# A bound on the index of each indirect gather in a DLRM forward pass

### What is the reference?

```python
h = jax.nn.relu(dense_x @ bw1 + bb1)                 # 13 -> 256
x_bottom = jax.nn.relu(h @ bw2 + bb2)                # 256 -> 128
sparse_embs = emb_tables[field_idx, sparse_x]        # tables (26, 12500, 128)
combined = jnp.concatenate([x_bottom[:, None, :], sparse_embs], axis=1)
interactions = jnp.einsum('bfd,bgd->bfg', combined, combined)
x_int = interactions[:, rows, cols]                  # upper triangle, 351 pairs
x_final = jnp.concatenate([x_bottom, x_int], axis=-1)
t = jax.nn.relu(x_final @ tw1 + tb1)
t = jax.nn.relu(t @ tw2 + tb2)
return jax.nn.sigmoid(t @ tw3 + tb3)
```

### What was edited?

Each of the 416 indirect gathers is given an upper bound for its indices, the last row of the flattened table (26 x 12500 - 1 = 324999), and the flag that says what happens to an index over the bound is set to skip the row silently and not to report an error. Before, no bound was given and the flag had its default. The row numbers are clamped by VectorE as before, so none is over the bound and no row is skipped.

```diff
                 for k in range(GATHERS):
                     nc.gpsimd.indirect_dma_start(
                         gathered[:, par, k, :], None, table,
-                        bass.IndirectOffsetOnAxis(rows[:, par, k:k + 1], 0)).then_inc(s_gather[par][k], 16)
+                        bass.IndirectOffsetOnAxis(rows[:, par, k:k + 1], 0),
+                        bounds_check=FIELDS * VOCAB - 1, oob_is_err=False).then_inc(s_gather[par][k], 16)
```

### Where does the old version spend its time?

One profiled execution on the slowest core, in us unless ns is written; L12 is line 12 of the kernel. 1 busy time (PEld: TensorE's weight loads), 2 busy tenths in 40 slices (PEclk: granted clock), 3 DMA queues, 4 the chain that ended last, 5 costly groups with the idle time before them and its releaser, 6 DMA issues.

```text
span 538.1 us, 8632 instructions
## 1 busy us (share of the span) xinstructions
PE 395.5 (73%) x1888; PEld 314.8 (58%) x1888; DVE 286.8 (53%) x1459; ACT 324.8 (60%) x1621; POOL 394.1 (73%) x422
## 2 busy tenths in 40 slices
PE   2767668686777876778776787767867777696875
PEld 1656556574656665557654675546656665475755
DVE  2354755546474454655547464454754547555464
ACT  1464866647676565765647666465765647656484
POOL 6777777777777777777777777777777777777770
PEclk9975868566685756857577576765768556675656
DMA  3212121111211221222121212211112112111120
GB/s 111 53 52 54 54 56 51 53 54 54 52 51 54 54 53 50 54 54 53 49 54 54 53 49 54 54 54 49 53 54 54 50 52 54 54 51 51 54 55 1
DMA packets 13928, 28.44 MB, mean 53 GB/s; under 512 B 6863, under 2 KB 7120, under 8 KB 13905
## 3 DMA queue, kind: packets, MB, share of 16 engines
q0 software_dynamic: 13312, 27.29, 19.1%
q1 hardware_dynamic: 606, 1.04, 0.7%
HBM read 28.29 MB, written 0.01 MB: 53 GB/s over the span
## 4 chain that ended last, share of the span: by engine, by line
POOL 66%; issue 29%; PE 1%; ACT 1%; DMA 1%; POOLq 1%; DVE 0%
POOL gathered L200 66%; DMA gathered<-in_emb,rows 1%; ACT dots L224 1%; PE top_bank L417 1%; PE p_bank L403 0%; POOLq L206 0%; POOLq L70 0%; PE t_bank L384 0%; DVE dots L343 0%; DVE vecs L341 0%; POOLq L198 0%; POOLq L195 0%; PE top_bank L425 0%; PE top_bank L430 0%; DVE top L303 0%
## 5 line engine op out<-in xcount | busy, mean ns | idle before, releaser
L200 POOL DMA_INDIRECT gathered<-in_emb,rows x416 | 393.5, 946 | 128.6 <-issue 126.5
L316 DVE COPY dots<-p_bank 26x28 f32<-26x28 f32 (+3 forms) x1280 | 240.4, 188 | 139.5 <-PE p_bank L403 121.7
L224 ACT COPY dots<-p_bank 26x28 f32<-26x28 f32 (+3 forms) x1280 | 242.5, 189 | 62.8 <-PE p_bank L403 47.1
L384 PE MATMUL t_bank<-ident,gathered 128*128 128x128 f32 x416 | 150.2, 396 | 133.0 <-DMA gathered<-in_emb,rows 131.5
L403 PE MATMUL p_bank<-vecs 128*128 128x104 f32 x1024 | 193.4, 353 | 1.1 <-ACT vecs L216 1.1
L384 PEld LDWEIGHTS t_bank<-ident,gathered 128*128 128x128 f32 x416 | 74.1, 186 | 196.9 <-DMA gathered<-in_emb,rows 189.6
L403 PEld LDWEIGHTS p_bank<-vecs 128*128 128x128 f32 x1024 | 176.3, 261 | 10.3 <-issue 6.1
L216 ACT COPY vecs<-t_bank 128x494 f32<-128x494 f32 (+4 forms) x323 | 76.9, 303 | 142.2 <-PE t_bank L384 140.9
L417 PE MATMUL top_bank<-dots,tw_pair 128*128 128x128 f32 x224 | 49.5, 412 | 1.4 <-ACT dots L224 1.4
L417 PEld LDWEIGHTS top_bank<-dots,tw_pair 128*128 128x128 f32 x224 | 48.6, 326 | 1.7 <-DVE dots L316 1.7
L303 DVE TENSOR_SCALAR top<-top_bank,square_sb 128x128 f32<-128x128 f32 x16 | 5.6, 350 | 74.0 <-PE top_bank L417 74.0
(11 more groups left out here) (17 smaller groups left out, 31.8 us busy)
## 6 DMA issues: line engine op xcount, KB each, us to landing
gathered<-in_emb,rows POOLq DMA_INDIRECT x416, 2.5
tw_pair<-in_pair_weights SPq DMA_DIRECT2D x1, 448.0 KB, 4.4
square_sb<-in_square SPq DMA_DIRECT2D x1, 227.5 KB, 3.1
index_sb<-in_index SPq DMA_DIRECT2D x1, 195.0 KB, 3.1
first_sb<-in_first SPq DMA_DIRECT2D x1, 117.0 KB
index_sb<-in_index SPq DMA_DIRECT2D x1, 19.5 KB, 1.6
probabilities<-prob SPq DMA_DIRECT2D x1, 7.5 KB
probabilities<-prob SPq DMA_DIRECT2D x1, 0.5 KB
```

The costliest lines, as they stand in the source:

```text
L200: nc.gpsimd.indirect_dma_start(gathered[:, par, k, :], None, table, bass.IndirectOffsetOnAxis(rows[:, par, k:k + 1], 0)).then_inc(s_gather ...
L224: last = nc.scalar.copy(to, at)
L316: last = nc.vector.tensor_copy(to, at)
L384: last = nc.tensor.transpose(t_bank[c % 2][:, (k - k0) * P:(k - k0 + 1) * P], gathered[:, par, k, :], ident[:])
```

### What were the times without the change?

| what | value |
|---|---|
| median of 3 runs | 539.38 us (539.38 to 539.88) |
| profiled execution, its own time | 540.06 us |
| its span in the profile | 538.1 us |
| busy POOL | 394.1 us (73%) |
| busy PE, TensorE matmul | 395.5 us (73%) |
| busy PEld, TensorE weight load | 314.8 us (58%) |
| busy ScalarE (ACT) | 324.8 us (60%) |
| busy VectorE (DVE) | 286.8 us (53%) |
| granted TensorE clock, mean | 0.673 of full speed |
| HBM read | 28.29 MB, 53 GB/s |

### What was expected?

The prediction took the kernel to be bound by GpSimd alone, through its 416 gathers. It added 416 x 0.019 = 8 us for index comparisons and nothing for hidden register writes, forecasting 547 us, range 531 to 583.

### What happened to the run time?

Slower: a run takes 4.2% more time than it did.

The kernel with the bound takes 562.1 us (561.71 to 562.58, 4 runs) against 539.61 us for the kernel before, timed beside it: 22.5 us more, a ratio of 1.0417 with a 95% interval of 1.0399 to 1.0435.

What follows compares the result with a forecast made beforehand.

Steps and rivals of the forecast that it cites:

- the direction: Whole kernel: slower by over 0.2%, chance 0.51; within 0.2% had 0.27, faster by over 0.2% had 0.22.
- GpSimd sets the end, and a cost per gather passes to it 416 times: GpSimd's gathers, one each 1.25 us: they alone bound the kernel, so any change to one gather reaches the end 416 times.
- a register write would be needed and be hidden: Ahead of each gather: the bound may need a register set, hidden because the sequencer runs ahead; no cost.
- the added work is 2% of the engine's 945 ns: GpSimd's work on each gather: a comparison adds 0.15 ns an index, about 19 ns a gather, 8 us in all.
- nothing would move if a default comparison were made anyway: GpSimd's work on each gather: if indices are already compared against a default, no change; within 0.2% had chance 0.27.
- a branch for each index would cost 39 us: GpSimd's work on each gather: skipping by a branch per index, descriptors closed up behind, costs 10% of 945 ns, 39 us.
- the form which doesn't report is the shorter path and could win 12 us: GpSimd's work on each gather: 3% less, 28 ns, gives 12 us back, 528 us; faster by over 0.2% had chance 0.22.

### Why the direction was right and the size wrong

The measured outcome is 22.5 us slower (562.1 against 539.61 us, ratio 1.0417), and its main cause is that GpSimd's own work for one indirect gather of 128 indices grows with a bound, from a median of 945 to 997 ns; the interval between gathers grew by 50.4 ns, 415 times, 20.9 us. The engine's own work is where it grew: the idle gap of 0.30 us ahead of each gather stayed. With the bound held in a register written once, so that the 416 register writes were gone, the kernel still took 561.52 us at 997 ns a gather. With the skip flag set and no bound, a gather stayed at 945 ns.

**That GpSimd sets the end, and a cost per gather passes to it 416 times: right.** The gaps between gathers stayed at 0.30 us, the spans differ by 22.2 us, and 20.9 of them are the longer interval; the rest is 0.6 us ahead of the first gather and 0.7 us behind the last, where TensorE's closing matmuls ran at a lower granted clock (0.50 against 0.95). TensorE passed it on as waiting: its idle time that ended with a gather's landing rose from 131.5 to 150.5 us.

**That a register write would be needed and be hidden: right for all but the first gather.** The trace has 416 writes of 29 ns. The last of them is at 528.2 us and the gather it belongs to starts at 544.1, (544.1 - 528.2) / 1.301 = 12 intervals later. That is the most that the sequencer is ahead: once the lead has built up in the first blocks, it falls to about 7 intervals, 8.7 us at the least, at the first gathers of a block and is back at 12 by its tenth, which hides a write of 29 ns at each of them. The first gather has nothing to hide behind: it started at 4.20 us with its own write and at 3.57 us where one write stood ahead of all, 0.6 us. This was left out of the sum.

**That the added work is 2% of the engine's 945 ns, 19 ns a gather and 8 us in all: this is the step that failed.** The direction was right and the term was mis-sized. It measured 50.4 ns, 5.3% of 945, and 20.9 us. The reasoning behind it was a division, 945 ns by 128 indices, 7.4 ns an index, and a comparison as a small part of that. The 945 ns are not spent on indices: with 64 indices in each gather and no bound, a gather took 903 ns, so an index is worth 0.66 ns and, if the cost is a straight line through the two sizes, about 861 ns don't depend on the number. With the bound the 64-index gather took 942 ns, and its interval grew by 39.2 ns where that of a 128-index gather grew by 50.4. On such a line the bound's cost is about half fixed (28 ns) and half by index (22 ns at 128). What was missed is the part that doesn't go by the index, which the division had no place for. That the per-index part, 0.175 ns, is close to the 0.15 ns that was guessed for all of it is a coincidence: the guess was 2% of 7.4 ns, and an index doesn't cost 7.4 ns. The right direction was in part luck too, as nothing in the trace before said that a comparison would be added; it had a chance of 0.51.

**That nothing would move if a default comparison were made anyway: not what happened.** A bound moved the gather with either setting of the flag. Setting the flag to silent skipping without a bound left the gather at 945 ns and the time at a ratio of 0.9999 (0.9989 to 1.0008), so the cost comes with the bound and not with the flag.

**That a branch for each index would cost 39 us: not of that size.** The bound added about half of that with silent skipping, and no row was over the bound in any run. Whether there is such a branch, no run shows.

**That the form which doesn't report is the shorter path and could win 12 us: half right.** With the bound kept and the report left on, the kernel took 567.41 us at 1010 ns a gather, so silence saves 13 ns a gather, 5.3 us in all, but only of what the bound had added. The saving was set against a kernel that had no bound and so nothing to save from. The 528 us that this rival gave also lay outside the stated range, which began at 531, though an end faster by over 0.2% had a chance of 0.22.

The Trainium skill, "DMA: Bandwidth & Descriptors", section "Anatomy of one DMA — SWDGE (gpsimd) path", calls descriptor generation a small and variable part of a DMA's fixed time of about 2 us, and says that many descriptors can be emitted before their added cost shows. The traces agree on the second point, with 42 ns for 64 more indices. On the first the measurement decides: the engine worked 0.945 us on a gather, of the 2.5 us to its landing. The Trainium skill, "Perfetto Trace Analysis", section "DMA Instruction — SWDGE (GPSIMD)", says that the profiler ends such a row when the descriptors are written and not when the data has moved. The traces agree here: the row lasts 0.945 us where the landing comes 2.5 us after the issue. By that rule the added 50 ns lie ahead of the last descriptor, on the engine, and not in the transfer; the data moved stays 27.29 MB on the gather queue in both profiles.

What stays open is whether the cost is a straight line in the number of indices, what the fixed 28 ns are then spent on (the reading of the register, another path through the code, or work for each of the 32 packets of a gather, whose number was the same with 64 rows), and whether rows that are in fact skipped would change the cost; none of these was tried.

### What carries over to other kernels?

Where GpSimd issues indirect gathers back to back and is the engine that others wait for, leave the bound off if the indices are already clamped: it cost 50 ns on a gather of 128 rows. If a bound is needed, silent skipping was 13 ns cheaper than reporting. Before pricing a change by the index, measure one gather at two sizes: here halving the indices took only 42 of 945 ns away, so fewer and fuller gathers are worth more than cheaper indices.

### What did the runs show of the hardware?

- A gather of 64 rows took 903 ns of GpSimd's time and one of 128 rows 945 ns; the gap of 0.30 us ahead of each was the same in all kernels. With the gap, a row of 512 bytes costs 1250.6 / 128 = 9.8 ns in full gathers and 1207.5 / 64 = 18.9 ns in half ones.
- A gather of 128 indices took 945 ns with no bound, whatever the flag, 997 ns with a bound and silent skipping, and 1010 ns with a bound and reporting.
- GpSimd's sequencer wrote the register for a gather 7 to 12 intervals ahead of its start, least at the first gathers of a block. The last write and its gather were 12 apart: 528.2 against 544.1 us in the kernel after, and 510.0 against 525.2 us, at 1.247 us each, with half as many indices. The Trainium skill, "Advanced Engine Details and Errata", section "Engine Queue Depths", gives 8 entries for GpSimd's queue; the greatest distance in these traces is larger, and the measurement decides for what a register write can hide behind here.
- A register write just ahead of the very first gather, with no gather before it to hide behind, moved that gather's start by 0.6 us, from 3.57 to 4.20 us, though the write itself lasts 29 ns. With 64 rows a gather it was 0.6 us too, from 7.2 to 7.8.
